# Convolution and mixture-of-experts block: fp32 experts on row halves, accumulating transfers in the norm, eight buffers in the final sum

**Profiler page.** How to read it: one execution, slowest core, us unless ns; L and a number is a source line. 1 busy time by engine, 2 the same in 40 slices (tenths; PEclk the granted TensorE clock), 3 DMA queues, 4 the chain that set the end, 5 groups by cost and what they waited for, 6 DMA issues and landing times.

```text
span 959.0 us, 17919 instructions
## 1 busy us (share of the span) xinstructions
PE 815.6 (85%) x4463; PEld 551.5 (58%) x4463; DVE 619.0 (65%) x1470; ACT 493.0 (51%) x858; POOL 593.6 (62%) x601
## 2 busy tenths in 40 slices
PE   4885978886299999999999999999696979999523
PEld 2672336655166666666666666666363657888423
DVE  3875668988656766666666666666454646766577
ACT  3222534453266666666666666666454646666300
POOL 3840005777777777777777777777777734444452
PEclk9797979998599999999999999999888999999855
DMA  8100003433444445445445445545243257776097
GB/s 188 26 1 1 0 12 126 146 116 118 159 122 148 131 152 152 131 147 152 137 141 155 134 141 152 143 121 166 90 138 111 80 175 230 241 235 223 34 296 230
DMA packets 72252, 129.40 MB, mean 135 GB/s; under 512 B 15861, under 2 KB 47790, under 8 KB 72208
## 3 DMA queue, kind: packets, MB, share of 16 engines
q1 hardware_dynamic: 50448, 107.10, 37.0%
q0 software_dynamic: 17408, 17.62, 5.7%
q10 hardware_dynamic: 4352, 4.20, 1.6%
HBM read 99.67 MB, written 29.71 MB: 135 GB/s over the span
## 4 chain that ended last, share of the span: by engine, by line
PE 47%; POOL 19%; issue 16%; DVE 12%; DMA 3%; ACT 2%; SPq 1%; DVEq 1%; POOLq 0%; ACTq 0%
PE bank L1348 22%; PE bank L1362 11%; POOL result_rows L558 10%; POOL expert_rows L550 7%; PE bank L1250 3%; PE bank L1374 2%; PE bank L1327 2%; PE bank L1264 2%; PE bank L1201 1%; PE bank L1269 1%; POOL expert_rows L567 1%; DVE y_and_rows L1146 1%; DMA w<-expert_w 1%; DVE stats L952 1%; PE bank L1185 1%
## 5 line engine op out<-in xcount | busy, mean ns | idle before, releaser
L558 POOL DMA_INDIRECT result_rows<-conv_all,dest_now x272 | 269.4, 991 | 139.8 <-issue 73.0
L1104 DVE TENSOR_TENSOR conv_all<-conv_all,bank 128x512 f32<-128x512 f32 x340 | 227.5, 685 | 190.8 <-ACT conv_all L684 158.7
L550 POOL DMA_INDIRECT expert_rows<-y_and_rows,slot_all x256 | 249.0, 973 | 156.3 <-DVE slot_all L985 78.5
L684 ACT ACTIVATE conv_all<-bank 128x512 f32<-128x512 f32 (+1 forms) x408 | 243.7, 597 | 176.9 <-PE bank L1348 172.1
L1348 PE MATMUL bank<-xT_hi_lo,w 128*128 128x512 f32 (+1 forms) x748 | 297.9, 398 | 25.2 <-DMA w<-expert_w 23.2
L1348 PE MATMUL bank<-xT_lo_hi,w 128*128 128x512 f32 (+1 forms) x748 | 284.0, 380 | 0.0
L1348 PEld LDWEIGHTS bank<-xT_hi_lo,w 128*128 128x128 f32 x748 | 143.2, 191 | 101.2 <-issue 69.3
L1362 PE MATMUL bank<-conv_all,w 128*64 128x512 f32 (+1 forms) x680 | 178.3, 565 | 0.0
L1348 PEld LDWEIGHTS bank<-xT_lo_hi,w 128*128 128x128 f32 x748 | 143.4, 192 | 22.6
L1362 PEld LDWEIGHTS bank<-conv_all,w 128*64 128x64 f32 x680 | 51.6, 136 | 78.8 <-issue 75.2
L1250 PE MATMUL bank<-quant_padded,conv_w_blocks 128*128 128x512 bf16 x288 | 71.7, 404 | 11.8 <-DVE quant_padded L871 7.2
(11 more groups left out here) (249 smaller groups left out, 1011.6 us busy)
## 6 DMA issues: line engine op xcount, KB each, us to landing
w<-expert_w SPq DMA_DIRECT2D x68, 704.0 KB
w<-expert_w SPq DMA_DIRECT2D x68, 192.0 KB
y_and_rows<-result_rows SPq DMA_DIRECT2D x16, 512.0 KB, 6.6
conv_all<-expert_rows SPq DMA_DIRECT2D x56, 132.0 KB
expert_w<-w_stacked SPq DMA_DIRECT2D x8, 704.0 KB
result_rows<-conv_all,dest_now POOLq DMA_INDIRECT x272
w_split<-expert_w SPq DMA_DIRECT2D x6, 704.0 KB
w_stacked<-expert_w SPq DMA_DIRECT2D x6, 704.0 KB
```

The lines of the kernel that those rows point to most:

```text
L550: nc.gpsimd.indirect_dma_start(xs, bass.IndirectOffsetOnAxis(ap=slot_all[:, s, k * GH + g:k * GH + g + 1], axis=0), rows_all[:, s, g, :], ...
L558: nc.gpsimd.indirect_dma_start(yout, bass.IndirectOffsetOnAxis(ap=destc[v][:, g:g + 1], axis=0), yrow[v][:, g, :], None, bounds_check=2 * ...
L684: nc.scalar.activation(sbuf[k % 3][0:m, :], h1_ps[k % 3][0:m, :], ACT.Silu).then_inc(silu_rdy, 1)
L1104: V.tensor_tensor(hbuf[k][0:m, :], sbuf[k % 3][0:m, :], h3, ALU.mult).then_inc(mul_rdy, 1)
```

**Starting point.**

| What | Value |
|---|---|
| median of 3 runs (lowest, highest) | 966.5 us (963.94, 968.71) |
| the profiled execution's own time, its span | 960.78 us, 959.0 us |
| TensorE busy, mean granted clock | 815.6 us (85%), 0.922 |
| VectorE busy | 619.0 us (65%) |
| GpSimd busy | 593.6 us (62%) |
| ScalarE busy | 493.0 us (51%) |
| DMA moved | 129.40 MB, mean 135 GB/s |
| chain that ended last | TensorE 47%, GpSimd 19%, issue 16%, VectorE 12%, DMA 3% |

**Reference program.**

```python
def quant_weight(w):                       # 4 bits
    t = jnp.tanh(w); t = t / (2 * jnp.max(jnp.abs(t))) + 0.5
    return 2 * round(t * 15) / 15 - 1
def conv(v):                               # two of them, 3x3, masked by pat
    v = conv3x3(quant_act(batchnorm(v, gamma1, beta1)), quant_weight(w1) * pat)
    v = conv3x3(quant_act(batchnorm(v, gamma2, beta2)), quant_weight(w2) * pat)
    return v
y = ln_over_channels(x)
x = x + conv(y) + y
t = tokens(x); r = layernorm(t)            # [16384, 64]
gates, experts = top2(softmax(r @ router_w.T))     # 8 experts, gates normalised
h = silu(r @ w1[e].T) * (r @ w3[e].T)      # 682 hidden units per expert
out = t + sum_over_2(gate * (h @ w2[e].T))
```

**Modification.** Norm: the maximum over the convolution weights goes across partitions by two small matmuls instead of GpSimd's all-reduce. ScalarE makes the quantised weight levels between its norm work and copies the turned weights; their turning moves in among the last pairs. The squares have two buffers. The spread of `rstd` uses transposes. The addition of y to x is a GpSimd-issued transfer that accumulates.

Experts: no high and low parts. w1 lies on array rows 0 to 63, w3 on rows 64 to 127, both whole fp32; x is copied to both halves. The last 42 units (of 682) are done for the first 256 rows of the tile on one row half and for the others on the other. Stacked weights shrink from 1408 to 768 columns.

Final sum: eight buffers instead of four, all loads issued at the start, loops unrolled, the first gate on ScalarE (16 instructions a pair), stores issued by SyncE.

```diff
-    WST = (2 * HT + 1) * 128
+    WST = KT * 128
...
-        xT = [[sb(f"xT_{p}_{u}", [128, T], F32R) for u in range(2)] for p in ("hi_lo", "lo_hi")]
-        RING = 4
-        yk = [[yb[:, (RING * k + v) * GP * C:(RING * k + v + 1) * GP * C] for v in range(RING)] for k in range(2)]
+        xT = [sb(f"xT_{u}", [128, T]) for u in range(2)]
+        yk = [[t[:, p * GP * C:(p + 1) * GP * C] for p in range(NP)] for t in (yb, cb)]
...
-            made(nc.gpsimd.partition_all_reduce(wmax_all[:], wmax[:], C, RED_MAX))
...
-                nc.gpsimd.tensor_tensor(stripe(xb, s), stripe(xb, s), stripe(yb, s), ALU.add).then_inc(x_res, 1)
+                nc.gpsimd.dma_start(stripe(xb, s), stripe(yb, s), accum_op=ALU.add).then_inc(x_res, 16)
...
+            def levels(n):                       # ScalarE, between square() of the pairs
+                if n == 0:
+                    act.wait_ge(wrec_rdy, 1)
+                    for k in range(2):
+                        ins = nc.scalar.activation(wc[:, k, :], wc[:, k, :], ACT.Copy, bias=0.5, scale=wrec[:, k:k + 1])
...
-            pipelined(act, square, sd, NP)
+            square(0)
+            square(1)
+            for p in range(NP):
+                sd(p)
+                if p + 2 < NP:
+                    square(p + 2)
+                if p < 6:
+                    levels(p)
+            act.wait_ge(zero_p, 1)
+            blocks(0)
+            blocks(1)
...
+            dve.wait_ge(wmt_rdy, 1)
+            one(V.tensor_reduce(wmax_row[:], wmt_ps, AX.X, ALU.max))
+            V.tensor_copy(wmax_spread[:], wmax_row[:].broadcast_to([2, C])).then_inc(wmr_rdy, 1)
...
-                        ins = mm(bc_ps[u][:, 128 * g:128 * g + 128],
-                                 wide[:].rearrange("p g c -> p (g c)")[:, S * u + 128 * g:S * u + 128 * g + 128],
-                                 ident[:], start=True, stop=True)
+                        ins = nc.tensor.transpose(bc_ps[u][:, 128 * g:128 * g + 128],
+                                                  wide[:].rearrange("p g c -> p (g c)")[:, S * u + 128 * g:S * u + 128 * g + 128],
+                                                  ident[:])
...
-                high()
                 dve.wait_ge(rsd_rdy, 2 * p + 2)
-                rstd(c, low(0), low(1), low(2))
+                rstd(c)
...
-                for ps, c, rdy in parts:
-                    for i in range(1 + two):
-                        rows_ = slice(TH * i, TH * i + (T >> two))
-                        for p in range(2):
-                            ins = mm(ps[k % 3][:, rows_], wbuf[i][u][:, 128 * c:128 * c + 128], xT[p][u][:, rows_],
-                                     start=p == 0, stop=p == 1)
-                    ins.then_inc(rdy, 1)
+                if k == HT:
+                    for i, (ps, rdy) in enumerate(((h1_ps, h1_rdy), (h3_ps, h3_rdy))):
+                        rows_, r = slice(TH * i, TH * i + TH), slice(C * i, C * i + C)
+                        mm(ps[k % 3][:, rows_], wbuf[i * two][u][r, TAIL:TAIL + 128], xT[u][r, rows_],
+                           start=True, stop=True).then_inc(rdy, 1)
+                    return
+                for i in range(1 + two):
+                    rows_ = slice(TH * i, TH * i + (T >> two))
+                    for ps, h, rdy in ((h1_ps, 0, h1_rdy), (h3_ps, C, h3_rdy)):
+                        ins = mm(ps[k % 3][:, rows_], wbuf[i][u][h:h + C, 128 * k:128 * k + 128], xT[u][h:h + C, rows_],
+                                 start=True, stop=True)
+                        if i == two:
+                            ins.then_inc(rdy, 1)
...
-                nc.scalar.activation(xT[0][u][:], turn_ps[:], ACT.Copy)
-                nc.scalar.activation(xT[1][u][0:C, :], turn_ps[C:2 * C, :], ACT.Copy)
-                nc.scalar.activation(xT[1][u][C:2 * C, :], turn_ps[0:C, :], ACT.Copy).then_inc(xt_sb, 1)
+                nc.scalar.activation(xT[u][:], turn_ps[:], ACT.Copy).then_inc(xt_sb, 1)
...
-                c(V.tensor_copy(hl[u][:, :, 0, :].bitcast(F32R), xr))
-                V.tensor_tensor(hl[u][:, :, 1, :], xr, hl[u][:, :, 0, :], ALU.subtract).then_inc(split_rdy, 1)
+                V.tensor_copy(hl[u], xr.unsqueeze(2).broadcast_to([128, 4, 2, C])).then_inc(split_rdy, 1)
...
-            def results(p, v):
-                sp.wait_ge(fin_rdy, 2 * p + 2)
+            for p in range(NP):
                 for k in range(2):
...
+            for p in range(NP):
+                sp.wait_ge(o_rdy, 2 * p + 6)
+                for h in range(2):
+                    sp.dma_start(outv[h, p], xb[64 * h:64 * h + 64, 2 * S * p:2 * S * (p + 1)]
...
+            for p in range(NP):                   # ScalarE, first gate
+                act.wait_ge(yk_in[p], 32)
+                y = yk[0][p].rearrange("p (g c) -> p g c", g=GP)
+                for g in range(GP):
+                    ins = nc.scalar.activation(y[:, g, :], y[:, g, :], ACT.Copy,
+                                               scale=gate[:, 0, 2 * p + g // GH, g % GH:g % GH + 1])
+                ins.then_inc(g0_rdy, 1)
```

More of the change, by code:

```diff
@@ L22 @@
 I32 = mybir.dt.int32
-RED_MAX = bass.bass_isa.ReduceOp.max
 ROUND = 1.5 * 2.0 ** 23
@@ L280, in conv_moe_kernel @@
         y_out = [sem(f"y_scatter{v}") for v in range(4)]
-        yk_in = [sem(f"results_in{v}") for v in range(RING)]
+        yk_in = [sem(f"results_in{p}") for p in range(NP)]
         gate_rdy = sem("gates_ready")
@@ L346, in conv_moe_kernel @@
         conv_ps = [bank[0], bank[1]]
-        w_bf = bank[6][:, :].bitcast(BF16)
+        w_bf = [bank[6 + k][:, 128:512].bitcast(BF16)[:, 0:TAPS * C] for k in range(2)]
         h1_ps, h3_ps, y_ps = bank[0:3], bank[3:6], bank[6]
@@ L474, in _ @@
                 sp.wait_ge(y_out[v], 64 * (NT // 4))
-            def results(p, v):
-                sp.wait_ge(fin_rdy, 2 * p + 2)
+            for p in range(NP):
                 for k in range(2):
[L479 to L485, removed]
+                    sp.dma_start(yk[k][p].rearrange("q (i n) -> q i n", i=2),
+                                 yout[p * 4 * S + k * TOK:(p + 1) * 4 * S + k * TOK, :]
+                                 .rearrange("(i q g) c -> q i (g c)", i=2, g=GH)).then_inc(yk_in[p], 16)
+            for p in range(NP):
+                sp.wait_ge(o_rdy, 2 * p + 6)
+                for h in range(2):
+                    sp.dma_start(outv[h, p], xb[64 * h:64 * h + 64, 2 * S * p:2 * S * (p + 1)]
+                                 .rearrange("c (i p) -> c i p", i=2 * IMG)).then_inc(o_out, 16)
             sp.wait_ge(o_out, 32 * NP)
@@ L515, in _, with residual @@
             ins.then_inc(zero_p, 1)
-            pool.wait_ge(wm_rdy, 1)
-            made(nc.gpsimd.partition_all_reduce(wmax_all[:], wmax[:], C, RED_MAX))
[L520 to L537, removed]
-                pool.wait_ge(y_rdy, s + 2)
-                nc.gpsimd.tensor_tensor(stripe(xb, s), stripe(xb, s), stripe(yb, s), ALU.add).then_inc(x_res, 1)
+            pool.wait_ge(small_in, 16 * NSMALL)
+            made(nc.gpsimd.tensor_copy(patf[:], pati[:]))
+            def residual(s):
+                pool.wait_ge(y_rdy, s + 2)
+                nc.gpsimd.dma_start(stripe(xb, s), stripe(yb, s), accum_op=ALU.add).then_inc(x_res, 16)
+            for s in range(4):
+                residual(s)
+            pool.wait_ge(wq_rdy, 4)
+            wv = wc[:].rearrange("o k (i t) -> o (k i) t", t=TAPS)
+            nc.gpsimd.tensor_tensor(wv, wv, patf[:].unsqueeze(1).broadcast_to([C, 2 * C, TAPS]),
+                                    ALU.mult).then_inc(wmask_rdy, 1)
+            for s in range(4, NS):
+                residual(s)
             def scatter_row(i):
@@ L585, in _ @@
                 scatter_y(j, j % 4)
-            def gate2(p, v):
-                pool.wait_ge(yk_in[v], (p - v) * (32 // RING) + 32)
-                y = yk[1][v].rearrange("p (g c) -> p g c", g=GP)
+            pool.wait_ge(gate_rdy, 1)
+            for p in range(NP):
+                pool.wait_ge(yk_in[p], 32)
+                y = yk[1][p].rearrange("p (g c) -> p g c", g=GP)
                 nc.gpsimd.tensor_tensor(y, y, gate_of(1, p), ALU.mult).then_inc(g2_rdy, 1)
[L593 to L596, removed]
         @block.scalar
@@ L604, in _, with square @@
             nc.scalar.activation(wc[:], wc[:], ACT.Tanh).then_inc(th_rdy, 1)
-            def square(p, v):
+            def square(p):
+                v = p % 2
                 for u in range(2):
@@ L617, in sd @@
                 act.wait_ge(sd_rdy, 2 * p + 1)
                 nc.scalar.activation(st[:, 1, :], st[:, 0, :], ACT.Sqrt).then_inc(sd_rdy, 1)
-            pipelined(act, square, sd, NP)
+            def levels(n):
[3 more added lines that the diff above has]
+                        ins = nc.scalar.activation(wc[:, k, :], wc[:, k, :], ACT.Copy, bias=0.5, scale=wrec[:, k:k + 1])
+                elif n == 1:
+                    act.wait_ge(wq_rdy, 1)
```

(115 more changed lines are left out.)

190 lines of the change are left out of this document (96 added, 94 removed).

**Effect.** The kernel now needs 2.3% less time.

The change makes the kernel faster: 944.23 us (median of 8 runs, 942.66 to 946.75) against 966.53 us before (8 runs, 963.30 to 968.71). The ratio is 0.9773, 95% interval 0.9755 to 0.9792, or 22.3 us less. The profiled execution took 944.62 us, with a span of 942.8 us.

The account below looks back on a forecast made before the run. The prediction took GpSimd's indirect transfers, not TensorE, to bound the kernel from first slots to last pad row. Its terms, 19 + 3 + 1 + 5 = 28 us less, led from 966.5 to 938 us, range 918 to 958.

Parts of the forecast that it names:

- the first term: Ahead of GpSimd's stage of indirect transfers: four savings of 6, 5, 6 and 2 us, 19 us less.
- the experts' 4 us: Expert tiles: 3 us less over the 14 tiles after the pads, and 1 us once from smaller weight loads.
- The final sum's 5 us: Final sum, DMA engines 0.99 busy at 306 GB/s: loads issued at once close gaps, 5 us less.
- GpSimd as the bound of the middle: First slots to last pad row: 7.2 indirect transfers per tile, 1.25 us each, 9.0 us; the stage can only start earlier.
- What lies ahead of GpSimd's transfers: Norm, weight turning and first pair's routing, before GpSimd's stage starts near 150 us: 19 us less.
- The wait on the all-reduce: Norm: the wait for the maximum across partitions, 8.02 us in the chain, gives 6 us back.
- The eight pairs: Norm: cheaper transposes and a second squares buffer save 6 us over eight pairs.
- The turning of the convolution weights: Before GpSimd's stage: this turning, still going on at 75.01 us, gives 5 us back.
- The first pair's routing without the split: Routing before GpSimd's stage: no split in the first pair saves 2 us.
- the sum of a tile: Experts: five and a half matmul pairs on overlapping row halves cost 5.0 us against 5.2, 0.2 us less a tile.
- The strongest way to the other side: Experts: row halves don't overlap, a tile takes some 14 us instead of 9, near 1240 us; slower by over 0.5%: 0.10.
- the later pairs' split: Routing of the pairs after the first: their split hides behind GpSimd, so no saving was counted.

**Why the prediction was right, and where it missed.**

The forecast was 938 us, 28 us less, of which 19 before GpSimd's transfers start, 4 in the experts' stage and 5 in the final sum. Measured were 944.2 us, 22.3 us less. The direction and the range held, and so did the size of the first term. The term that failed is the experts' 4 us, which came out as a loss of 2.3 us. The final sum's 5 us came near what was measured, but by a wrong reason.

**Main cause.** The norm stage got shorter, and what follows handed most of it on. With the norm's part alone the kernel took 947.8 us against 965.9 us, 18.1 us less. With the experts' part alone it took 968.2 us, 2.3 us more; with the final sum's part alone 959.3 us, 6.6 us less. The sum is -22.4 us. In the traces the first convolution begins at 65.84 instead of 82.92 us and GpSimd's first row scatter at 134.66 instead of 152.43 us.

**GpSimd as the bound of the middle.** I said that its indirect transfers, one each 1.25 us and about 7.2 per tile, hold the stage up to the last pads, so that this stage can only start earlier. From the first row scatter to the last pad issued passed 615.4 us before and 618.6 us after, although VectorE and ScalarE had less work and TensorE other matmuls. When GpSimd had two of four result scatters per tile taken away, the time fell by 23.9 us more. (Half of the rows then got no expert result.) The statement holds, but narrowly. The 480 transfers of this stretch took 615.4 us before, that is 1.28 us each and not 1.25, or 9.2 us per tile by the same 7.2; TensorE needed 8.96 us a tile before and 9.02 us after. So TensorE runs ahead slowly and is shown fully busy from 300 to 650 us in both kernels; it pays for its lead in the waits before three loads of weights, 23.2 us in the trace before and 17.7 us in that after. With both up matmuls of a block on the same row half, a tile took 13.30 us and the time was 1223.4 us, so in that kernel TensorE is the bound.

**What lies ahead of GpSimd's transfers, 19 us forecast, 17.8 in the traces.** The parts were off and offset one another, so that the sum came out as near as it did is in part luck. The wait on the all-reduce: 6 us expected, and the first norm step does begin 6.0 us earlier. But with the maximum by matmuls alone only 4.0 us were won: in the first pair VectorE then waited for ScalarE's square root (3.1 us, 1.28 us of it the load of a table) and for GpSimd's work on the weight levels, which the rest of the norm's change moves. The eight pairs: 6 us expected from cheaper transposes and the second squares buffer. From VectorE's first norm step to the end of the last statistics passed 50.4 us before and 41.6 us after, 8.7 us less. Rows of the timeline before show a cause that I had not seen:

```profile
27.89 0.17 DVE L793 TENSOR_TENSOR stats<-stats 128x16 f32<-128x16 f32 x1
27.91 3.15 POOL L529 TENSOR_SCALAR conv_w<-conv_w 64x1152 f32<-64x1152 f32 x1
28.10 3.00 DVE L794 TENSOR_SCALAR stats<-stats 128x16 f32<-128x16 f32 x1
...
33.06 1.27 DVE L815 TENSOR_TENSOR y_and_rows<-y_and_rows,bank 128x512 f32<-128x512 f32 x2
...
37.17 2.48 POOL L539 TENSOR_TENSOR x_all<-x_all,y_and_rows  x2
37.32 1.14 DVE L793 TENSOR_TENSOR stats<-stats 128x16 f32<-128x16 f32 x1
38.49 1.19 DVE L794 TENSOR_SCALAR stats<-stats 128x16 f32<-128x16 f32 x1
...
53.57 2.03 PE L1201 MATMUL bank<-ident,rstd_wide 128*128 128x128 f32 x16
58.86 2.03 PE L1201 MATMUL bank<-ident,rstd_wide 128*128 128x128 f32 x16
```

Beside GpSimd's operations these three steps last 3.00, 1.14 and 1.19 us where they take 0.17 us alone: 4.8 us on a path where each step waits for the one before. The change gives the level work to ScalarE and the additions of y to transfers. One GpSimd operation is left, the mask, and still costs once (timeline after):

```profile
36.37 2.49 POOL L533 TENSOR_TENSOR conv_w<-conv_w,pat_f 64x1152 f32<-64x1152 f32 x1 [4.58 <-ACT conv_w L629]
...
37.12 1.78 DVE L837 TENSOR_TENSOR stats<-stats 128x16 f32<-128x16 f32 x1
```

The Trainium skill, "SBUF — State Buffer", section "SBUF: two separate sides", says that VectorE and GpSimd share a pair of ports under an exclusive lock: a GpSimd operation, or a VectorE one that runs in a two-port mode or has two inputs in SBUF, holds it for the whole instruction, whichever starts first. The traces agree, with 3.00 us beside 3.15 us. They also show VectorE steps that are not held: the two multiplications at 33.06 us, which read one input from PSUM, take 1.27 us beside GpSimd's masking (31.15 to 37.20 us), as they do elsewhere, and beside the issue of an accumulating transfer (24.58 to 25.78 us in the trace after) the small steps keep their 0.17 us.

The cheaper transposes show too. Where nothing else holds it, TensorE works through the pairs without a gap: from one spread to the next pass 58.86 - 53.57 = 5.29 us before; after, the next one follows at 31.23 us, 4.33 us later:

```profile
26.90 1.07 PE L1223 MATMUL bank<-ident,rstd_wide 128*128 128x128 f32 x8
```

Sixteen records of 2.03 us have become eight of 1.07 us, which gives the difference of 0.96 us a pair, up to 7.7 us over eight pairs as an estimate. With the 4.8 us of held steps that is more than the 8.7 us found; against it stand the mask, which still costs once, and the last pairs, which in the kernel after ran at a granted clock of 0.50 (between 50 and 60 us), where the same eight transposes took 1.97 us. No run took one of the two away alone, nor the second squares buffer.

The turning of the convolution weights: 5 us expected; between the last statistics and the batch norm stood 3.2 us (73.63 to 76.81 us) and stand 0.9 us (58.91 to 59.80 us), 2.3 us less. The first pair's routing without the split: 2 us expected, 0.7 us found (from the convolution's start to the first row scatter 69.5 and 68.8 us). So 6.0 + 8.7 + 2.3 + 0.7 = 17.7 us, where 6 + 6 + 5 + 2 had been forecast.

**The experts, 4 us less forecast, 2.3 us more measured.** The failed step is the sum of a tile, 0.2 us less from the row halves. The up projection of a full tile itself did nearly as forecast: it took 3.00 + 2.36 = 5.36 us before (5.2 forecast); after, ten matmuls take 2.78 + 1.92 = 4.70 us and the pair for the last 42 units 0.43 us by its records, 5.13 us (5.0 forecast). What I left out is the change between row halves and the whole array. Without up and down (2.73 us) a tile of before has 8.96 - 5.36 - 2.73 = 0.87 us for its eight transposes, one of after 9.02 - 5.13 - 2.73 = 1.16 us. The timelines show where, first of before, then of after:

```profile
401.81 0.59 PEld L1374 LDWEIGHTS bank<-ident,conv_all 128*128 128x128 f32 x4
402.04 0.60 PE L1374 MATMUL bank<-ident,conv_all 128*128 128x128 f32 x4
402.40 0.51 PE L1348 MATMUL bank<-xT_hi_lo,w 128*128 128x512 f32 x1
```

```profile
406.96 0.42 PEld L1396 LDWEIGHTS bank<-ident,conv_all 128*128 128x128 f32 x4 [0.76 <-issue]
406.96 0.66 PE L1396 MATMUL bank<-ident,conv_all 128*128 128x128 f32 x4
407.55 1.99 PE L1369 MATMUL bank<-xT,w 64*128 64x512 f32 x8
```

Before, where transposes and up matmuls both use the whole array, the weight load of the four transposes starts 0.23 us ahead of them, and the next up matmul follows 0.36 us after their start. After, where they stand between matmuls on row halves, load and transposes start together and the next up matmul follows after 0.59 us. The other four transposes stood next to the down matmuls on column halves before, too, and grew less, from 0.52 to 0.58 us from start to start. Full tiles hide their 0.06 us behind GpSimd. Tiles of two halves, which come after the pads and are not hidden, grew from 8.85 to 9.07 us: 12 x 0.22 + 2 x 0.06 = 2.8 us. The first tile after the wait adds 0.9 us (its first 12 matmul records took 5.49 us with the experts' part, 4.62 us before, both behind an idle TensorE), and the smaller load of weights gives 4.20 - 3.15 = 1.05 us back: 2.6 us, with 2.3 us measured. The Trainium skill, "TensorEngine Tiling (Array Packing)", section "Key Properties", says that a change of tiling mode drains TensorE; the weight load that no longer runs ahead agrees with it, but no run here took the change away alone.

The strongest way to the other side was that row halves don't overlap, with near 1240 us. They do. With both matmuls of a block put on one half, a tile took 13.30 us and the kernel 1223.4 us (one run).

**The split that left the routing.** I said that the later pairs' split hides behind GpSimd. It brought even less: with the experts' part alone tile 0 began 3.6 us later. Windows of before and of this kernel over one stretch of the routing:

```profile
160.00:180.00 20.00, 17.57 (x140) 12.21 (x139) 18.13 (x63) 7.42 (x16) 15.13 (x16) 1.00 0.43 151
```

```profile
160.00:180.00 20.00, 19.02 (x127) 13.75 (x127) 14.94 (x52) 6.37 (x16) 15.32 (x16) 0.78 0.37 116
```

VectorE's busy time fell from 18.13 to 14.94 us, yet TensorE's granted clock fell from 1.00 to 0.78, that is, part of the stretch ran at 1.2 instead of 2.4 GHz, and a pair's 16 turning matmuls took 3.4 to 3.8 us in the chain where most had taken 2.05. So the work saved on VectorE did not shorten the routing, and slower matmuls stand in its chain. It cost almost nothing here, since GpSimd at that time still worked through its 100 rows ahead: in the trace after, it waited once, for 1.95 us. Why the clock fell was not tested; TensorE ran 127 matmul records in these 20 us instead of 140.

**The final sum, 5 us forecast, 6.6 measured.** I said that the DMA engines hold this stage, 0.99 busy at 306 GB/s, and that loads issued at once close their gaps. They do: the stage moved 386 GB/s between 910 and 920 us, where it had moved 306 GB/s between 930 and 940 us before. But that window of before also has VectorE busy for 9.42 of 10 us, and from 920 to 950 us it was busy for 28.9 of 30 us while the DMA engines' share was 0.82, 0.99 and 0.79. So VectorE was taken nearly without a gap, which the prediction left out, and the change took the first gate off it. The rows before:

```profile
L1146 DVE TENSOR_TENSOR y_and_rows<-y_and_rows,gates 128x1024 f32<-128x1024 f32 x8 | 13.0, 1622 | 8.1 <-DMA y_and_rows<-result_rows 8.1
L1157 DVE TENSOR_TENSOR y_and_rows<-y_and_rows 128x1024 f32<-128x1024 f32 x8 | 12.8, 1602 | 2.5 <-POOL y_and_rows L591 1.8
```

The rows after:

```profile
L759 ACT ACTIVATE y_and_rows<-y_and_rows,gates 128x64 f32<-128x64 f32 x128 | 30.7, 341 | 13.5 <-DMA conv_all<-result_rows 13.5
...
L1184 DVE TENSOR_TENSOR y_and_rows<-y_and_rows,conv_all 128x1024 f32<-128x1024 f32 x8 | 11.7, 1467 | 20.8 <-ACT y_and_rows L759 20.8
```

VectorE had 13.0 + 12.8 us of these and 10.4 us of additions to x, 36.2 of the stage's 48.8 us; now it has 22.0 us. The bound is now ScalarE: its 128 gate instructions take 30.7 us end to end, 3.8 us a pair, and VectorE waits 20.8 us for them. The stage's chain from 903 us to 934 us is these instructions. How much of the 6.6 us comes from the gate's move and how much from the loads was not tested, so the nearness of the 5 us is luck.

**What to carry to other kernels.**

Ask first which engine's list can't be shortened, here GpSimd's 480 transfers up to the pads: work taken off the others while it runs brought nothing here, and what lies ahead of its start was worth nearly its full length. Before a stage's time is put down to its DMA share, look at every engine in the same window: in the final sum VectorE was as full as the DMA engines. When an engine's share of work shrinks, look for small steps beside another engine's large ones: three VectorE steps of 0.17 us lasted 5.3 us in this norm. A tile's sum has to hold the changes between array shapes as well as the matmuls; here 0.29 us of them outweighed 0.23 us won in the up projection.

**What the runs showed that was not expected.**

- A GpSimd elementwise operation in SBUF holds up a VectorE step of 16 elements a partition to its own end: 3.00 us beside 3.15 us, in the kernel before and again with the maximum by matmuls. VectorE multiplications with one input in PSUM were not held (1.27 us for two, beside GpSimd and elsewhere).
- Two fp32 matmuls on different row halves take the time of one: three blocks in 2.78 us, and in 5.34 us on one half.
- GpSimd's all-reduce over 64 partitions shows as 0.37 us in its own record, and the operation that needs its result starts at 22.85 us, after 8.09 us in which the engine is shown idle:

```profile
14.14 0.37 POOL L518 PARTITION_ALL_REDUCE conv_w_max_all<-conv_w_max  x1 [5.72 <-issue]
14.57 0.19 POOL L521 CAST pat_f<-pat_i 64x9 f32<-64x9 int32 x1
22.85 0.25 POOL L522 TENSOR_SCALAR conv_w_rec<-conv_w_max_all 64x2 f32<-64x2 f32 x1 [8.09 <-issue]
```
